# Projections of a fused attention and expert layer: another order of each block's work on all engines

### What is the reference?

```python
mod = (_silu(c) @ wmod).reshape(2, 6, 1, -1)          # shift, scale and gate rows
h = _layernorm(x, axis=-1) * (1 + ca) + sa            # x: (2, 2048, 256)
qkvg = h @ w_attn                                     # 1024 q, 512 k, 512 v, 8 gates
q, k = _rope(q), _rope(k)
log_g = jax.nn.log_sigmoid(6.906768 + gates)
log_G = jnp.cumsum(log_g, axis=1)
# then: attention, projection, routing, experts
```

### What was edited?

The order of the six pairs, four value tiles, the gates and the next block's input changes on every engine. The statistics of block 1 are taken before the loop, those of block n + 2 within block n; x of block n + 1 is normalized after the first value tile. TensorE computes pairs 2 and 3, and 4 and 5, back to back, and the gates of the next block before the last value tile. The rests of pairs 4 and 5 are taken in the next block, and all rests are taken by VectorE. SyncE issues attention's first loads at the start of the last block. In the diff, unchanged parts are cut.

```diff
...
-    ON_POOL = (1, 4)
...
                 g = n * PC + c
                 b, t = divmod(n, NB)
                 dst, h0 = (q_rows, HC * c) if c < QC else (k_rows, HC * (c - QC))
-                wait_lo(sp, g)
+                sp.wait_ge(lo_done, g + 1)
                 sp.dma_start(dst[b, :, h0:h0 + HC, :, t, :, :].rearrange("w h f a t -> (h f) w (a t)"),
                              halves[:, g % HL, :, :, :].rearrange("p w a t -> p w (a t)")).then_inc(hl_st[g % HL], 16)
 
...
                     sp.wait_ge(xn_done, n + 1)
                     sp.dma_start(xt[:, n % 2, :, :], x_t[n + 2]).then_inc(x_in[n % 2], 16)
 
-            def first_part():
-
-                sp.wait_ge(pair_mm, (BLOCKS - 1) * PC)
+            def start_attention():
+
+                sp.wait_ge(v_mm, (BLOCKS - 1) * ST)
                 sp.wait_ge(row_done, len(chunks))
                 wait_landed(sp, early, NB)
                 load_scored(sp, first.q_part, first.k_part, q_rows, k_rows, 0, 0, 1, 0, first.part_in)
...
                 sp.dma_start(half_log.rearrange("r (c t) -> (r c) t", t=CL), g["sc"]).then_inc(early.logs_st, 16)
 
             more(0)
+            gates(0)
             for n in range(BLOCKS):
-                gates(n)
+                begin, end = n == 0, n == BLOCKS - 1
+                if end:
+                    start_attention()
+                    logits()
+                if not begin:
+                    pair(n - 1, 4)
+                values(n, 0)
+                if not begin:
+                    pair(n - 1, 5)
                 pair(n, 0)
-                if n == BLOCKS - 1:
-                    first_part()
-                    logits()
-                values(n, 0)
+                more(n + 1)
+                values(n, 1)
                 pair(n, 1)
-                values(n, 1)
                 pair(n, 2)
-                more(n + 1)
                 values(n, 2)
+                if not end:
+                    gates(n + 1)
+                values(n, 3)
                 pair(n, 3)
-                values(n, 3)
-                pair(n, 4)
-                if n == BLOCKS - 1:
-                    logs()
-                pair(n, 5)
+            logs()
+            pair(BLOCKS - 1, 4)
+            pair(BLOCKS - 1, 5)
 
         @block.scalar
         def _(act):
...
                 if n:
                     act.wait_ge(gate_mm, n)
                     act.wait_ge(h_lo_done, n)
-                    act.wait_ge(pair_mm, (n - 1) * PC)
+                    act.wait_ge(v_mm, (n - 1) * ST)
                 for k in range(KD):
                     last = nc.scalar.activation(h[:, k, :], px[:, k, :], ACT.Identity,
                                                 scale=keep.scale1[:, n // NB, k:k + 1], bias=keep.shift1[:, n // NB, k:k + 1])
...
             for s in range(1, NB):
                 table(s)
             act.wait_ge(ones_done, 1)
+            std(1)
+            gates(0)
             for n in range(BLOCKS):
-                after = n + 1 < BLOCKS
-                gates(n)
+                begin, end = n == 0, n == BLOCKS - 1
+                if not begin:
+                    high(n - 1, 5)
+                values(n, 0)
+                if not end:
+                    normalise(n + 1)
                 high(n, 0)
-                if after:
-                    std(n + 1)
-                values(n, 0)
                 high(n, 1)
-                if after:
-                    normalise(n + 1)
+                if not end:
+                    modulate(n + 1)
+                else:
+                    exponential()
                 values(n, 1)
-                high(n, 2)
-                if after:
-                    modulate(n + 1)
-                values(n, 2)
-                if n == BLOCKS - 1:
-                    exponential()
-                high(n, 3)
-                if n == BLOCKS - 1:
-                    logarithm()
                 if 0 <= n - ROWS_FROM < len(chunks):
                     copy_row(n - ROWS_FROM)
+                high(n, 2)
+                if end:
+                    logarithm()
+                values(n, 2)
+                high(n, 3)
+                if n + 2 < BLOCKS:
+                    std(n + 2)
                 values(n, 3)
+                if not end:
+                    gates(n + 1)
                 high(n, 4)
-                high(n, 5)
+            high(BLOCKS - 1, 5)
             turned_logs()
 
         @block.gpsimd
...
                 g = n * PC + c
                 pool.wait_ge(xy_done, g + 1)
                 if g >= EO:
-                    pool.wait_ge(hi_done, g - EO + 1)
-                wait_lo(pool, g - EO)
+                    pool.wait_ge(lo_done, g - EO + 1)
                 nc.gpsimd.tensor_tensor(eo[:, g % EO, 0, :], turned(g, 0)[:, 0, :], turned(g, 1)[:, 1, :], ALU.subtract)
                 nc.gpsimd.tensor_tensor(eo[:, g % EO, 1, :], turned(g, 0)[:, 1, :], turned(g, 1)[:, 0, :], ALU.add).then_inc(eo_done, 1)
-
-            def low(n, c):
-                g = n * PC + c
-                pool.wait_ge(hi_done, g + 1)
-                nc.gpsimd.tensor_tensor(lo(g).bitcast(F32R), eo[:, g % EO, :, :], hi(g), ALU.subtract).then_inc(pool_lo_done, 1)
 
             nc.gpsimd.memset(eps[:, :], LN_EPS).then_inc(eps_done, 1)
             nc.gpsimd.memset(vt[:, :, :, HD - 1:HD], 1.0).then_inc(ones_done, 1)
...
             for n in range(BLOCKS):
                 for c in range(PC):
                     rotate(n, c)
-                    if c - 1 in ON_POOL:
-                        low(n, c - 1)
 
         @block.vector
         def _(dve):
...
 
             def low(n, c):
                 g = n * PC + c
-                if c in ON_POOL:
-                    return
                 dve.wait_ge(hi_done, g + 1)
                 nc.vector.tensor_tensor(lo(g).bitcast(F32R), eo[:, g % EO, :, :], hi(g), ALU.subtract).then_inc(lo_done, 1)
 
...
                 weights_rest(c)
             dve.wait_ge(wv_hi_done, 1)
             nc.vector.tensor_tensor(wv_lo[:, :, :], early.wv[:, :, 0:KW], wv_hi[:, :, :].bitcast(F32), ALU.subtract).then_inc(wv_lo_done, 1)
+            stats(1)
             for n in range(BLOCKS):
-                after = n + 1 < BLOCKS
+                begin, end = n == 0, n == BLOCKS - 1
                 turn(n, 0)
-                if after:
-                    stats(n + 1)
+                if not begin:
+                    low(n - 1, 4)
                 turn(n, 1)
-                if after:
+                if not begin:
+                    low(n - 1, 5)
+                if not end:
                     norm(n + 1)
+                else:
+                    magnitude()
+                turn(n, 2)
                 low(n, 0)
-                turn(n, 2)
-                if not after:
-                    magnitude()
+                if end:
+                    reciprocals()
+                turn(n, 3)
                 low(n, 1)
-                turn(n, 3)
-                if not after:
-                    reciprocals()
+                turn(n, 4)
+                if end:
+                    scan()
                 low(n, 2)
-                if after:
+                if not end:
                     rest(n + 1)
-                turn(n, 4)
-                if not after:
-                    scan()
+                if n + 2 < BLOCKS:
+                    stats(n + 2)
+                turn(n, 5)
                 low(n, 3)
-                turn(n, 5)
-                if not after:
-                    sums()
-                low(n, 4)
-                low(n, 5)
+            sums()
+            low(BLOCKS - 1, 4)
+            low(BLOCKS - 1, 5)
 
         @block.tensor
         def _(pe):
...
             table(2)
             table(3)
             for n in range(BLOCKS):
+                end = n == BLOCKS - 1
                 if n:
-                    gates(n)
                     pair(n, 0)
                     pair(n, 1)
                 values(n, 0)
                 pair(n, 2)
-                values(n, 1)
-                if n + 1 < BLOCKS:
+                pair(n, 3)
+                if not end:
                     transpose_in(n + 1)
-                pair(n, 3)
                 if 0 <= n - ROWS_FROM < len(chunks):
                     modulation_row(n - ROWS_FROM)
+                values(n, 1)
+                pair(n, 4)
+                pair(n, 5)
                 values(n, 2)
-                pair(n, 4)
-                if n == BLOCKS - 1:
+                if not end:
+                    gates(n + 1)
+                else:
                     carry()
                 values(n, 3)
-                pair(n, 5)
             turn_logs()
         return m.sems
 

...
```

(12 more changed lines are left out.)

### Where does the old version spend its time?

How to read it: one execution, slowest core, us unless ns; L and a number is a source line. 1 busy time by engine, 2 the same in 40 slices (tenths; PEclk the granted TensorE clock), 3 DMA queues, 4 the chain that set the end, 5 groups by cost and what they waited for, 6 DMA issues and landing times. The chain is left out here.

```text
span 2254.8 us, 37911 instructions
## 1 busy us (share of the span) xinstructions
PE 2013.7 (89%) x13199; PEld 1376.1 (61%) x13199; DVE 1792.6 (80%) x2636; ACT 1296.5 (57%) x2168; POOL 797.6 (35%) x745
## 2 busy tenths in 40 slices
PE   7787847999999999999999999699924999999994
PEld 5565633444444444444444444499823999999994
DVE  5666656999999999999999999677768777777773
ACT  4333326777777777777777776244410666656562
POOL 3666640111111111101111111166616566666663
PEclk9989878999999999999999999699955999999997
DMA  5666559333444433344443330344441344434444
GB/s 186 230 209 207 195 197 221 78 87 90 122 117 117 120 76 86 95 122 117 117 115 78 88 96 19 102 130 129 121 140 35 76 85 88 85 85 88 81 85 107
DMA packets 156104, 260.57 MB, mean 116 GB/s; under 512 B 44568, under 2 KB 120160, under 8 KB 149472
## 3 DMA queue, kind: packets, MB, share of 16 engines
q1 hardware_dynamic: 127792, 214.07, 34.0%
q0 software_dynamic: 15840, 22.29, 6.2%
q10 hardware_dynamic: 12304, 22.02, 3.0%
HBM read 162.40 MB, written 100.14 MB: 116 GB/s over the span
## 5 line engine op out<-in xcount | busy, mean ns | idle before, releaser
L984 ACT ACTIVATE att_sb_a<-att_ps_s,att_sb_fg,att_sb_f 128x1024 f32<-128x1024 f32 x384 | 459.2, 1204 | 283.3 <-PE att_ps_s L1121 267.4
L1022 DVE TENSOR_TENSOR keep_sb_store<-keep_sb_store,att_sb_a 128x1024 f32<-128x1024 f32 (+1 forms) x528 | 533.7, 1038 | 35.1 <-ACT att_sb_a L984 33.0
L940 POOL TENSOR_SCALAR_AFFINE_SELECT att_sb_dec<-att_sb_dec 128x128 f32<-128x128 f32 x256 | 131.5, 514 | 937.9 <-ACT att_sb_dec L974 937.9
L1140 PE MATMUL att_ps_off<-att_sb_a,att_sb_v 128*64 128x512 f32 x1520 | 389.0, 601 | 0.3 <-DVE att_sb_part L1049 0.3
L1121 PEld LDWEIGHTS att_ps_s<-keep_sb_late,att_sb_k 64*128 64x128 f32 x1920 | 158.7, 185 | 159.1 <-issue 86.8
L1121 PEld LDWEIGHTS att_ps_s<-att_sb_q,att_sb_k 64*128 64x128 f32 x1896 | 156.3, 185 | 156.3 <-issue 86.4
L1773 ACT ACTIVATE ffn_sb_h<-ffn_ps_p,ffn_sb_b_cols 128x256 f32<-128x256 f32 x320 | 152.0, 477 | 173.2 <-PE ffn_ps_p L1964 131.9
L1121 PE MATMUL att_ps_s<-keep_sb_late,att_sb_k 64*128 64x512 f32 (+3 forms) x1920 | 247.2, 381 | 0.0
L1121 PE MATMUL att_ps_s<-att_sb_q,att_sb_k 64*128 64x512 f32 (+2 forms) x1896 | 242.6, 380 | 0.0
L1038 DVE SCALAR_TENSOR_TENSOR att_sb_a<-att_ps_s,att_sb_dec 128x1024 f32<-128x1024 f32 (+3 forms) x256 | 210.1, 821 | 40.2 <-PE att_ps_s L1121 35.2
L1878 DVE TENSOR_TENSOR ffn_sb_h_lo<-ffn_sb_h,ffn_sb_h_hi 128x256 fp32r<-128x256 f32 x320 | 213.1, 709 | 33.4 <-ACT ffn_sb_h_hi L1766 22.6
(11 more groups left out here) (257 smaller groups left out, 3670.7 us busy)
## 6 DMA issues: line engine op xcount, KB each, us to landing
q_rows<-early_sb_halves SPq DMA_DIRECT2D x32, 1024.0 KB, 4.1
att_sb_k<-k_rows SPq DMA_DIRECT2D x60, 512.0 KB, 16.0
ffn_sb_raw<-L_ffn_W ACTq DMA_DIRECT2D x36, 512.0 KB
close_sb_nT<-num_rows SPq DMA_DIRECT2D x34, 512.0 KB, 4.0
k_rows<-early_sb_halves SPq DMA_DIRECT2D x16, 1024.0 KB, 4.8
keep_sb_late<-q_rows SPq DMA_DIRECT2D x32, 512.0 KB, 14.0
num_rows<-att_sb_num SPq DMA_DIRECT2D x64, 256.0 KB, 2.4
att_sb_hb<-half_log SPq DMA_DIRECT2D x15, 1024.0 KB, 22.9
```

Of the source, the lines that this page charges most:

```text
L940: nc.gpsimd.affine_select(out=tile, in_=tile, compare_op=ALU.is_ge, fill=0.0, base=0, pattern=[[1, P]], channel_multiplier=-1).then_inc(de ...
L984: nc.scalar.activation(x, s_ps[slot(op)][:, :, :], ACT.Square, scale=f[:, p, i - 1, s:s + 1], bias=fg[:, p, i - 1, s:s + 1]).then_inc(sq_d ...
L1022: nc.vector.tensor_tensor(x[:, :, c:TB], x[:, :, c:TB], y[:, :, c:TB], ALU.max).then_inc(max_done, 1)
L1140: last = nc.tensor.matmul(ps[h * HD:(h + 1) * HD, c:TB], v_tile, a[:, a_slot(op), h, c:TB], start=(s == 0), stop=(s == (ST * i if kind == ...
```

### What were the times without the change?

| what | us |
|---|---|
| median of 3 runs | 2249.56 (2249.27 to 2249.83) |
| the profiled execution's own time | 2256.52 |
| its span | 2254.8 |
| TensorE busy | 2013.7 (89%) |
| VectorE busy | 1792.6 (80%) |
| ScalarE busy | 1296.5 (57%) |
| GpSimd busy | 797.6 (35%) |
| mean granted TensorE clock | 0.943 |

### What was expected?

A loop of waits, TensorE for the next x and VectorE for pairs, was taken to bound blocks. Seven blocks at 30.5 instead of 37.4 us give 48 us, less 2 to 3 for the tail: net about 45, 2204 us, range 2192 to 2226.

### Faster or slower?

The edit saved 3.1% of the run time.

The kernel after takes 2179.22 us (median of 4 runs, 2178.22 to 2179.84) against 2249.41 us: a ratio of 0.969, with an interval of 0.9673 to 0.9707.

What follows compares the result with a forecast made beforehand.

Steps and rivals of the forecast that it cites:

- no engine bounded a block, and a loop through the late x did: Projection blocks of 37.4 us: TensorE waits for the next block's normalized x (4.6 us a block), then VectorE for pairs.
- the transposes would come with the input just ready: TensorE in each block: transposes come behind pair 3 as x is ready, so the wait of 4.6 us goes.
- the lowered clock would come back: TensorE's clock of 0.91 over 36 us, put down to the idle stretch, recovers: about 3 us a block.
- VectorE would need 28.3 us a block: VectorE per block: 14.1 us of turns, 6 x 1.5 of rests, 2.2 for rest of h, 3 for statistics and norm.
- some bubbles bring a block to 30.5 us: Projection block: VectorE and TensorE both near 28 us plus some bubbles make 30.5 us, 7 less than before.
- the tail gives back 2 to 3 us: End of the projection: a tail of two rests behind the last sums costs 2 to 3 us of the gain.
- the two rests on GpSimd were not the cause: Blocks before: the late x, not GpSimd's rests of pairs 1 and 4 (2.4 us each), makes them long; no chance given.
- it would end slower if rests and rotations excluded each other on most meetings: Projection blocks: all six rests cost 2.4 us, ScalarE delays value tiles; blocks of 38 us, 2255 us; slower 0.04.

### Why was the prediction wrong in size and right in direction?

The main cause of the measured gain is that two waits of every block are gone or nearly gone, each in front of the in-order queue of an engine that others stand behind. The first is TensorE's for the normalized x of the next block (4.6 us a block before, 1.0 to 1.3 after): with only x made early, the old kernel fell from 2249.4 to 2220.1 us. The second is VectorE's for the high half of a block's last pair: with the rests of pairs 4 and 5 put back to the block's end, the new kernel rose from 2179.2 to 2214.3 us; with the one rest deferred on top of the early x, the old kernel fell by another 16.4 us, to 2203.7. Blocks went from 37.4 to 31.7, 29.2 and, with the whole change, 27.7 us. These two edits on the old kernel give 46 of the 70 us; what makes the other 24 is shown only in part.

- **That no engine bounded a block, and a loop through the late x did.** Right, but only half of it. The prediction named one wait (4.6 us before the transposes) and priced it, with the clock and a part of VectorE's wait for TensorE. It left out VectorE's other wait, for the last high half at each block's edge: seven times 3.7 to 3.8 us, 26.2 in all. It is no consequence of the late x: with x early it stayed at 3.8 us, though the prediction's sum took VectorE as nearly full and so assumed it gone. A misreading without effect: the 32.5 us before the transposes are six waits of 4.6 and 4.8 us around block 0, not seven of 4.6.
- **That the transposes would come with the input just ready.** Nearly. TensorE still waits 1.0 to 1.3 us for x there in each block, and that is almost all of its idle time in the blocks of the kernel after.
- **That the lowered clock would come back.** Right. The mean granted clock of the blocks went from 0.91 to 1.00. It fell behind the idle stretch: in the kernel before TensorE had stood 4.6 us before the transposes of block 4, and in the four microseconds behind them the granted clock was 0.50, which is 1.2 of 2.4 GHz:

```profile
152.00:156.00 4.00, 4.00 (x14) 3.32 (x13) 0.00 (x0) 3.40 (x4) 2.16 (x1) 0.50 0.25 92
156.00:162.00 6.00, 6.00 (x23) 4.23 (x22) 4.52 (x4) 0.59 (x1) 2.08 (x1) 0.98 0.53 167
```

  The Trainium skill, "TensorE: Matmul & The Clock Gate", section "What's actually happening", has TensorE at half rate after it was idle and at full rate after it was busy; the trace agrees, with 0.50 and then 0.98.
- **That VectorE would need 28.3 us a block with two more rests at 1.5 us each.** Too much. It was busy 94% of blocks of 27.7 us, so about 26.1 us. Rests make 1.2 us of the difference: one cost 1.30 us in the mean. The remaining 1 us is in the adding up, as operations that follow each other overlap a little: between the gates of blocks 2 and 7 of the kernel after, VectorE's groups add up to 139.7 us, and it was busy for 130.9. The 1.50 us of before was 1.21 us in 24 of 32 rests and 2.3 in the eight that met one of GpSimd's own rests (2.4 us each). Those are gone with the rests that left GpSimd, and not by the new order: with all rests on VectorE and the old order the mean was 1.29 us, with the new order and two rests on GpSimd 1.67. What is left are meetings with rotations, in which GpSimd pays (2.06 us instead of 1.56 for a rotation's first half), where it has slack (it stood 67 us before these operations).
- **That some bubbles bring a block to 30.5 us.** This is the step that failed. The 30.5 us were VectorE's 28.3 and 2.2 of bubbles, which had no row behind them. A block took 27.7 us, VectorE's 26.1 and 1.6 of idle time, and TensorE was idle only about 1 us in each. The old kernel with x early and the last rest still at the block's end had 31.7, so 30.5 was near to a kernel in which that wait stayed. The miss of 2.8 us a block is 17 us over the six blocks measured.
- **That the tail gives back 2 to 3 us.** Wrong in sign, and the second part of the miss, some 9 us. The last block and the sums behind it got 11.3 us shorter (57.0 to 45.7 us), where the forecast comes to about 4.5 (7 for a block, less 2 to 3). The prediction had not priced the carry matmul, which held TensorE's queue for 16.2 us ahead of a value tile and a pair. Moving it alone gave 4.3 us. The load of the gate logits, issued sooner, took VectorE's wait from 7.6 to 2.8 us by the traces. How the remaining 7 us divide was not tried.
- **That the two rests on GpSimd were not the cause.** Right: putting all on VectorE left the old kernel at 2246.6 us, and putting them back left the new one at 2181.6 us.
- **That it would end slower if rests and rotations excluded each other on most meetings.** It did not end slower. They do meet mostly (a rotation's first half took about 2.2 us and not 1.29 in 39 of 48 cases, before in 14 of 48), but the one delayed was GpSimd, the engine with time to spare.

The gains do not add up by single edits. The deferral of one rest was worth 16 us on the old order, and that of two rests 35 us in the new one; what the second rest has of the difference was not tried. From the old kernel with both edits (2203.7 us) to the new one 24.5 us are left; by the traces about 11.5 of them are in the tail, 9 in the blocks and 6 ahead of block 1 (by the gates' place in the order, 1.4 us of the 6 belong to the tail). Whether TensorE's new order makes the last two, or the other moves do, was not tried.

### What carries over to other kernels?

In a pipeline of in-order engines, look at the block's edge: an instruction that consumes the end of a long chain through other engines belongs behind the next block's first independent work, since everything queued after it pays for its wait. Read each wait of a block separately, and ask of each whether it is a consequence of another or would stand by itself. A tiny matmul that closes a scalar chain can hold more time than a whole tile, so place it by when its input is ready, and expect back only what the chain behind it doesn't take.

### What did the runs show of the hardware?

A VectorE operation on two tiles of SBUF and a GpSimd operation hardly run at the same time here, and the one that starts later is the one delayed. In the kernel after, a rest that starts at 128.95 us takes 1.21 us, and the rotation that starts at 129.11 takes 2.21 instead of 1.29, so 0.92 more, of the 1.05 us for which the rest still ran:

```profile
128.95 1.21 DVE L492 TENSOR_TENSOR early_sb_halves<-proj_sb_eo,early_sb_halves 128x1024 fp32r<-128x1024 f32 x1
129.11 2.21 POOL L434 TENSOR_TENSOR proj_sb_eo<-early_sb_turned 128x512 f32<-128x512 f32 x1 [1.19 <-DVE early_sb_turned L485]
...
131.25 2.35 DVE L485 TENSOR_TENSOR early_sb_turned<-proj_ps_pc,proj_sb_cs 128x1024 f32<-128x1024 f32 x2 [1.09 <-PE proj_ps_pc L619]
131.27 1.29 POOL L435 TENSOR_TENSOR proj_sb_eo<-early_sb_turned 128x512 f32<-128x512 f32 x1
```

The other way round, in the kernel before, GpSimd's own rest starts first, and VectorE's takes 2.35 us:

```profile
284.44 2.44 POOL L441 TENSOR_TENSOR early_sb_halves<-proj_sb_eo,early_sb_halves 128x1024 fp32r<-128x1024 f32 x1
...
285.61 2.35 DVE L502 TENSOR_TENSOR early_sb_halves<-proj_sb_eo,early_sb_halves 128x1024 fp32r<-128x1024 f32 x1 [3.75 <-ACT early_sb_halves L345]
```

The turns, which read one operand from PSUM, take their 2.35 us for two beside a GpSimd operation and leave it at 1.29. The Trainium skill, "SBUF — State Buffer", section "SBUF: two separate sides", describes this as an exclusive lock on a shared pair of ports that whoever starts first holds for the whole instruction, for a VectorE operation with two SBUF inputs; these rows agree to within 0.13 us. The order in which the two start decides which engine pays: a rest that stands right behind a turn starts 0.16 us before the rotation that this turn releases.
